# Graph attention with residual LayerNorm on one core: places of the edge batches' work in the tile sequence

## The edit

On VectorE the last two turns of the weights go ahead of the first batch's flags, and these go behind tile 10's sums, statistics and the transpose of tile 13's mask; the second batch's flags go behind the transpose of tile 14's mask and the count of tile 15. TensorE's pieces move to match: slots of the first batch from chunk (10, 6) to (11, 7), its compaction from (11, 2) to (12, 5), the second batch from tile 12 to tile 13, the heads from (13, 7) and (14, 0) to (14, 0) and (14, 1), and what follows by one chunk or so. At the end `finish_rows` goes ahead of the merged sums, and `merge_rows` is cut in two, `take_shares` of both last tiles first.

```diff
--- before.py
+++ after.py
@@ -787,23 +787,22 @@
                 first_low(t, C - 1)
 
             PE_HOOKS = {
-                (10, 6): [lambda: edge_slots(0, C1, "f_act1_done", "f_slot1_done")],
-                (11, 2): [first_edges],
-                (12, 3): [lambda: edge_slots(C1, EC + 1, "f_act2_done", "f_slot2_done")],
-                (12, 4): [lambda: fold_parts(len(BATCH) - 2)],
-                (12, 5): [second_edges],
-                (12, 7): [spread_edges],
-                (13, 1): [lambda: fold_parts(len(BATCH) - 1)],
-                (13, 7): [lambda: edge_heads(0)],
-                (14, 0): [lambda: edge_heads(1)],
-                (14, 1): [lambda: edge_sums(0, 4)],
-                (14, 2): [lambda: edge_sums(4, 8)],
-                (14, 3): [lambda: edge_sums(8, 12)],
-                (14, 4): [lambda: edge_sums(12, T - 2)],
-                (14, 6): [over_heads],
-                (14, 7): [edge_rows],
-                (15, 2): [row_means],
-                (15, 3): [place_rows],
+                (11, 7): [lambda: edge_slots(0, C1, "f_act1_done", "f_slot1_done")],
+                (12, 5): [first_edges],
+                (13, 0): [lambda: edge_slots(C1, EC + 1, "f_act2_done", "f_slot2_done"),
+                          lambda: fold_parts(len(BATCH) - 2)],
+                (13, 2): [second_edges],
+                (13, 4): [spread_edges, lambda: fold_parts(len(BATCH) - 1)],
+                (14, 0): [lambda: edge_heads(0)],
+                (14, 1): [lambda: edge_heads(1)],
+                (14, 2): [lambda: edge_sums(0, 4)],
+                (14, 3): [lambda: edge_sums(4, 8)],
+                (14, 4): [lambda: edge_sums(8, 12)],
+                (14, 5): [lambda: edge_sums(12, T - 2)],
+                (14, 7): [over_heads],
+                (15, 0): [edge_rows],
+                (15, 3): [row_means],
+                (15, 4): [place_rows],
             }
             for t in range(2, T):
                 ready(t)
@@ -1198,7 +1197,7 @@
                 fast(v.reciprocal(frstd, frstd))
                 v.tensor_scalar(row, row, fms[:, 0:1], frstd, ALU.subtract, ALU.mult).then_inc(S["f_row_done"], 1)
 
-            def merge_rows(i):
+            def take_shares(i):
 
 
                 t = TS + i
@@ -1211,6 +1210,9 @@
                                        in1=eps[:, t:t + 1], op0=ALU.mult, op1=ALU.add)
                 fast(v.scalar_tensor_tensor(out=by_quarter(yy, t), in0=by_quarter(xs, t), scalar=in_last[:, i:i + 1],
                                             in1=shares(i), op0=ALU.mult, op1=ALU.add))
+
+            def merge_rows(i):
+                t = TS + i
                 dve.wait_ge(S["mm_done"], t + 1)
                 v.scalar_tensor_tensor(out=yy[:, t, :], in0=ps[t % PB][:, :], scalar=mcoef[:, i, 0:1],
                                        in1=yy[:, t, :], op0=ALU.mult, op1=ALU.add).then_inc(S["y_done"], 1)
@@ -1254,32 +1256,31 @@
                     turn_weights(t - 6)
 
 
-            find_active(0, C1, "adjv1_in", C1, "f_act1_done")
-            make_hots(0, C1, "f_slot1_done", "f_hot1_done")
+            for n in (2, 3):
+                turn_weights(n)
             row_scales((T - 6) // OG)
             plain_sums(T - 6)
             plain_stats(T - 6)
             transpose_mask(T - 3)
             plain_scale(T - 6)
-            for n in (2, 3):
-                turn_weights(n)
+            find_active(0, C1, "adjv1_in", C1, "f_act1_done")
+            make_hots(0, C1, "f_slot1_done", "f_hot1_done")
 
             plain_sums(T - 5)
             plain_stats(T - 5)
-            find_active(C1, EC, "adjv2_in", EC2, "f_act2_done")
             transpose_mask(T - 2)
             plain_scale(T - 5)
+            count_mask(T - 1)
+            find_active(C1, EC, "adjv2_in", EC2, "f_act2_done")
             make_hots(C1, EC, "f_slot2_done", "f_hot2_done")
-            count_mask(T - 1)
+            row_scales((T - 4) // OG)
             slots_found()
-            row_scales((T - 4) // OG)
-            edges_found()
-
             plain_sums(T - 4)
             plain_stats(T - 4)
-            row_scales((T - 2) // OG)
+            edges_found()
             transpose_mask(T - 1)
             plain_scale(T - 4)
+            row_scales((T - 2) // OG)
             mark_rows()
             for w in range(2):
                 turn_rows(w)
@@ -1296,14 +1297,16 @@
             join_edges()
             row_sums()
             end_rows()
+            finish_rows()
+            for i in range(2):
+                take_shares(i)
             merge_rows(0)
             plain_stats(T - 2)
-            finish_rows()
             plain_scale(T - 2)
-
             merge_rows(1)
             plain_stats(T - 1)
             plain_scale(T - 1)
+
             dve.wait_ge(S["nch_done"], 1)
             nch = dve.value_load(nch_i[0:1, 0:1], min_val=1, max_val=CH)
 
```

## The computation

```python
q = (x[sub] @ Wq.T + bq).reshape(-1, 8, 64)          # 10000 pairs (sub, obj), both below 1500
k = (x[obj] @ Wk.T + bk).reshape(-1, 8, 64)
att = ((q * k).sum(-1) / 8).T
scores = zeros((8, 2048, 2048)).at[:, sub, obj].set(att)
scores = where(adj == 0, -inf, scores)               # adj: 2048 x 2048 of 0/1, diagonal 1
scores[:, i, i] = 1e-07
attn = softmax(scores, axis=2)
y = x + (attn.sum(axis=0) / 8) @ x                   # x: 2048 x 512
out = layernorm(y, axis=-1)
```

## The kernel as it stood

| what | value |
| --- | --- |
| time, median of 3 | 161.22 us (160.02 to 161.64) |
| profiled execution | 161.48 us, span 159.7 us |
| TensorE busy | 139.1 us (87%), 854 matmuls |
| VectorE busy | 112.9 us (71%), 359 instructions |
| ScalarE busy | 72.6 us (45%) |
| GpSimd busy | 83.6 us (52%), 79 gathers of `adjv` |
| granted TensorE clock, mean | 0.948 of full |
| chain that ended last | GpSimd 42%, TensorE 22%, issue 14%, VectorE 12%, DMA 7% |

### Its profile

How to read it: one execution, slowest core, us unless ns; L and a number is a source line. 1 busy time by engine, 2 the same in 40 slices (tenths; PEclk the granted TensorE clock), 3 DMA queues, 4 the chain that set the end, 5 groups by cost and what they waited for, 6 DMA issues and landing times.

```text
span 159.7 us, 2627 instructions
## 1 busy us (share of the span) xinstructions
PE 139.1 (87%) x854; PEld 63.2 (40%) x854; DVE 112.9 (71%) x359; ACT 72.6 (45%) x174; POOL 83.6 (52%) x89
## 2 busy tenths in 40 slices
PE   6988999899999999999999920999999999999800
PEld 2332334344444444444444400355444355545300
DVE  3477799989685955569985701799786989663970
ACT  0365679776568557267365560007720412500220
POOL 1677778777777777777777777870004200000020
PEclk9999999999999999999999995579999999999975
DMA  5999999999999999999999998100012000030021
GB/s 144 262 293 319 388 313 320 325 213 248 269 273 218 202 222 283 230 225 307 240 232 301 215 209 239 30 0 4 0 57 90 21 4 4 0 131 0 4 80 72
DMA packets 19177, 27.91 MB, mean 175 GB/s; under 512 B 4268, under 2 KB 8748, under 8 KB 19160
## 3 DMA queue, kind: packets, MB, share of 16 engines
q1 hardware_dynamic: 11304, 17.00, 40.6%
q10 hardware_dynamic: 5200, 10.49, 26.1%
q0 software_dynamic: 2656, 0.22, 1.9%
HBM read 23.45 MB, written 4.27 MB: 174 GB/s over the span
## 4 chain that ended last, share of the span: by engine, by line
POOL 42%; PE 22%; issue 14%; DVE 12%; DMA 7%; ACT 1%; DVEq 0%
POOL adjv L413 42%; PE ps L610 7%; PE ps L616 6%; DMA adjv<-in_adj_dram,key_i 5%; PE banks L683 2%; DMA pr<-_gnn_rel_pair_index_dram 2%; DVE stats L960 2%; DVE maskT L920 2%; PE banks L610 1%; PE banks L645 1%; PE banks L616 1%; DVE yy L1215 1%; DVE yy L955 1%; DVE yy L1212 1%; PE ea L664 1%
## 5 line engine op out<-in xcount | busy, mean ns | idle before, releaser
L413 POOL DMA_INDIRECT adjv<-in_adj_dram,key_i x79 | 79.2, 1003 | 27.2 <-issue 23.8
L506 ACT ACTIVATE mask<-adjf 128x512 f16<-128x512 f32 x58 | 36.8, 645 | 7.8 <-DMA adjf<-in_adj_dram 7.8
L610 PE MATMUL ps<-xh,maskT 128*128 128x512 f16 x128 | 39.6, 392 | 0.4 <-DVE maskT L920 0.4
L616 PE MATMUL ps<-xl,maskT 128*128 128x512 f16 x128 | 39.5, 391 | 0.0
L616 PE MATMUL banks<-xl,maskT 128*128 128x512 f16 x128 | 37.1, 379 | 1.1 <-ACT xl L498 0.5
L610 PE MATMUL banks<-xh,maskT 128*128 128x512 f16 x128 | 37.0, 379 | 1.0 <-ACT xh L493 0.8
L920 DVE STREAM_TRANSPOSE maskT<-mask 128x1024 f32<-128x1024 f32 x16 | 19.9, 1241 | 7.6 <-ACT mask L506 7.1
L519 ACT ACTIVATE yb<-yy,shift,rstd 128x512 f32<-128x512 f32 x16 | 13.0, 814 | 16.7 <-DVE shift L967 16.7
L616 PEld LDWEIGHTS ps<-xl,maskT 128*128 128x128 bf16 x128 | 12.8, 100 | 16.1 <-issue 1.8
L513 ACT ACTIVATE std<-mv 128x1 f32<-128x1 f32 x16 | 3.2, 202 | 34.6 <-DVE mv L962 28.0
L616 PEld LDWEIGHTS banks<-xl,maskT 128*128 128x128 bf16 x128 | 12.2, 98 | 17.1 <-ACT xl L498 1.9
(11 more groups left out here) (184 smaller groups left out, 115.0 us busy)
## 6 DMA issues: line engine op xcount, KB each, us to landing
adjf<-in_adj_dram ACTq DMA_DIRECT2D x32, 256.0 KB, 9.3
adjf<-in_adj_dram SPq DMA_DIRECT2D x32, 256.0 KB, 10.4
out_dram<-yb SPq DMA_DIRECT2D x7, 512.0 KB, 8.4
xs<-in_x_dram ACTq DMA_DIRECT2D x3, 512.0 KB, 15.6
xs<-in_x_dram SPq DMA_DIRECT2D x3, 512.0 KB, 16.1
adjv<-in_adj_dram,key_i POOLq DMA_INDIRECT x79, 3.6
yy<-in_L_gnn_Wq_dram SPq DMA_DIRECT2D x4, 256.0 KB, 11.7
yy<-in_L_gnn_Wk_dram SPq DMA_DIRECT2D x4, 256.0 KB, 12.1
```

Source lines behind the costliest of these rows:

```text
L413: pool.indirect_dma_start(out=out_, out_offset=None, in_=table, in_offset=bass.IndirectOffsetOnAxis(ap=index, axis=0)).then_inc(S[done], 16)
L506: ins = a.activation(by_word(t, q), columns(t, q), ACT.Copy, accum_out=parts[:, t, q:q + 1])
L610: ins = mm(ps[t % PB][:, :], maskT[:, t % TB, c, :, b], xh[:, 2 * c + b, :], start=(c == 0 and b == 0), stop=False)
L616: ins = mm(ps[t % PB][:, :], maskB[:, t % TB, c, :, b], xl[:, 2 * c + b, :], start=False, stop=(c == C - 1 and b == 1))
```

## Measured

New time over old: 0.9598, so faster.

The changed kernel took 154.48 us (median of 4 runs, 153.92 to 155.76), the kernel before 161.43 us (median of 4 in the same job). The ratio is 0.9598, with a 95% interval of 0.9524 to 0.9672: 4.0% faster. The profiled execution has a span of 153.1 us against 159.7 us.

The account below looks back on a forecast made before the run. The prediction took the first batch's flag gathers to bound the kernel around 92 to 100 us; 161.2 - 9.3 (wait and clock) + 1.6 (heads) + 0.4 (extra chunk) - 0.4 (tail) = 153.5 us, range 151.5 to 156.3 us.

Parts of the forecast that it names:

- the wait for the first batch's flags: TensorE's 7.4 us wait at the slots in chunk (10, 6), claimed to shrink to 0.6 us.
- the clock would stay up: Around 96 to 104 us, without the long idle, TensorE's clock was to give back half of some 5 us: 2.5 us.
- TensorE's wait and its clock: Main term, at the first batch: wait cut from 7.4 to 0.6 us plus 2.5 us of clock, together 9.3 us earlier.
- a wait at the second batch: At the second batch's gathers: claimed to land near 110 us with no slack; no wait was booked there.
- the new wait at the heads: At (14, 0): TensorE arrives at 118.9 us, marks and turns are ready at 120.5 us, costing 1.6 us.
- The placed shares: Shares placed after the heads, at 146.7 us before, were to come some 7.3 us earlier.
- The 0.4 us for one more chunk ahead of the shares: One more chunk of tile 15 before the shares, net of a shorter heads stretch, was to cost 0.4 us.
- The tail: At the end chain on VectorE, finishing the rows while the shares are placed was to save 0.4 us.
- 0.6 us and 0.4 us that did not come: Two forecast costs: 0.6 us of TensorE's wait left at the first batch, 0.4 us for one more tile 15 chunk.
- The way to a slower kernel: Gathers slip, TensorE stands long at (11, 7) and (14, 0), half clock over tiles 12 to 14: about 163.5 us; slower, 0.02.

## Afterwards

### Why the prediction was right, and which of its terms were not

The forecast was 153.5 us, in a range of 151.5 to 156.3 us, and clearly faster; the kernel took 154.48 us.

1. **Right: the wait for the first batch's flags would go.** TensorE had stood 7.4 us and VectorE 8.25 us; in the changed kernel neither waits there, since VectorE turns the weights (4.05 us), does tile 10 and transposes tile 13's mask in that time and comes to the flags at 99.58 us, when they have landed. The forecast had left 0.6 us of TensorE's wait.

2. **Right: the clock would stay up.** The granted clock is 1.00 from 96 to 104 us, where it was 0.50. The Trainium skill, "TensorE: Matmul & The Clock Gate", section "Part 1: The HAM clock gate", says that an idle TensorE is put to half rate, 1.2 GHz; the traces agree, with 0.50 behind a wait of 7.4 us. The forecast took half of some 5 us for it, 2.5 us. That fits: in the kernel before two 128x512 matmuls take 0.85 us from 100.3 to about 105.5 us, and 0.43 us behind that. The prices it quoted for one matmul, 305 ns and 188 ns, mix large and small ones and are not the cost of either.

3. **The step that doesn't hold as a cause: TensorE's wait and its clock were booked as the gain** (7.4 - 0.6 + 2.5 = 9.3 us). As a ledger of TensorE up to the heads' matmuls that is sound: its waits there fell from 8.0 us (7.4, 0.3 and 0.3) to 3.9 us (2.5 and 1.4), the clock gives some 2.6 us, one more chunk stands ahead (0.86 us), which makes 5.8 us by this estimate where the heads come 5.9 us earlier. But neither entry is a gain by itself. With the wait in the kernel before filled with spare matmuls, the clock stayed at 1.00 and the time was 160.49 us, ratio 0.9989 [0.9955, 1.0024]: this prices the clock alone, at nothing that can be measured, as VectorE was still turning the weights when TensorE had its tile ready. With VectorE's order at the first batch alone put back in the changed kernel, TensorE still worked through that stretch at full clock, but then stood 6.2 us at the second batch's slots, and the kernel took 161.45 us, ratio 1.0042 [1.0002, 1.0082]: nothing was left of the gain.

4. **The main cause** is the order of VectorE's queue, with TensorE's pieces moved to fit it. What stood behind the flags in it (weights' turns, tile 10, the masks of tiles 13 and 14) now stands ahead of the two waits. VectorE comes to the second batch's flags at 111.91 us instead of 115.40 us, and from there to the heads' matmuls it takes 10.01 us instead of 12.45 us. The mask of tile 14 and the count of tile 15, done by then, are some 2 us of VectorE's work (an estimate from the trace before); that they, and not TensorE's later places, shorten this stretch was not tested by itself. Together that is 5.9 us of the 6.6 us between the spans. It takes both batches: the first batch's part alone gave a ratio of 0.983 (a stall of 3.1 us and low clock at the second batch), the second batch's part alone 1.007, and both 0.960. That VectorE's order is needed is shown by the 161.45 us without it; whether it would do without TensorE's new places is open, as no run has that mix.

5. **Left out: a wait at the second batch.** The forecast let it land near 110 us with no wait. In the changed kernel's profile it landed at 111.9 us, and TensorE waited 2.5 us. Without those gathers the kernel took 153.12 us, so the wait costs about 1 us and not 2.5, as far as ratios with overlapping intervals can tell: TensorE's tile matmuls reach that place only little earlier. In another profile, of the changed kernel with only its tail put back, the same wait was 0.5 us. The forecast was low by 1.0 us.

6. **Right in size: the new wait at the heads**, 1.6 us forecast, 1.4 us measured, but partly by luck: TensorE was to be there at 118.9 us and the marks and turns at 120.5 us, and in the trace both came later, at 120.6 us and 121.8 us. The placed shares were to come 7.3 us earlier and came 5.9 us earlier; the second batch's wait is the likely part of that. The 0.4 us for one more chunk ahead of the shares did not show: from the heads to the shares it took 18.89 us, against 18.83 us.

7. **The tail** was put at 0.4 us. The traces have 0.7 us from the placed shares to the end (12.29 us against 13.02 us), but only 0.1 us of that in the reordered chain up to the last normalisation. With the tail alone put back the kernel took 154.52 us, the same within the interval.

The total came nearer than its terms: the wait that was left out was in part made up by the 0.6 us and 0.4 us that did not come. The way to a slower kernel that the forecast named, gathers slipping and long stalls at half clock, did not come about. The kernel with VectorE's order put back had such a stall, 6.2 us at chunk (13, 0) with a clock of 0.50 behind it, though VectorE's order made it and not late gathers, and it took 161.45 us.

### What to carry to other kernels

When two in-order queues stand at the same late transfer, price the one whose queued work the others will need next. The time that the other engine stands idle is a gain only if that work comes forward with it; filling it, which kept the clock up, bought nothing here (ratio 0.9989). Work that needs nothing of the transfer (here 4 us of weights' turns) belongs ahead of the wait, but the next wait on the same stream has to be moved with it, or the stall only moves there. Ask also how near the next binding resource is: here removing the second wait of 2.5 us gave about 1 us, with intervals that overlap.

### What the runs showed of the hardware

Most of the gathers on GpSimd take 0.94 us, at a pitch of 1.25 us, but one takes far longer, 2.24 to 2.98 us, in each trace in which gathers run under the first batch's `make_hots`. In the changed kernel, GpSimd and VectorE:

```profile
101.41 2.63 POOL L413 DMA_INDIRECT adjv<-in_adj_dram,key_i  x1 [0.30 <-issue]
104.34 0.94 POOL L413 DMA_INDIRECT adjv<-in_adj_dram,key_i  x1 [0.30 <-issue]
```

```profile
100.79 2.42 DVE L1054 TENSOR_TENSOR area<-iota_f,slot 128x2176 f16<-128x2176 f32 x1
```

The slow gather ends 0.8 us behind VectorE's instruction. The same happens in the kernel before (a gather of 2.24 us from 101.62 us, under one of 2.42 us from 100.62 us), while in the changed kernel the weights' turns from 90.78 us (4.05 us) leave the gathers at 0.94 us. The Trainium skill, "SBUF — State Buffer", section "Who interferes with whom", says that a VectorE instruction with two SBUF inputs contends with a GpSimd instruction that reads SBUF; these rows agree, as the instructions over the slow gathers have two inputs in SBUF, the turns have one, and a gather reads its indices (`key_i`) there. So do the gathers of 1.37 to 1.75 us between 12 and 30 us in the kernel before, which lie under VectorE's `area<-xh,xs`, again with two inputs; no run tests it by itself. By the difference to 0.94 us, the slow gather puts off the last ones by 1.3 us in the kernel before and 1.7 us in the changed one.

TensorE's clock stayed at 1.00 behind the waits of 1.4 us and 2.5 us in the changed kernel, and was 0.50 behind those of 3.1, 6.2, 7.4 and 8.2 us in the other kernels shown.

The flags that VectorE waited for landed at 97.2 to 100.6 us for the first batch and at 109.9 to 111.9 us for the second, from one profiled execution to another. Differences of 1 us between single profiles of this kernel mean little.
